# First attention of a transformer kernel: transposes in 64-row tiles, projections in 64-column tiles, a new order of the steps, and the slots written out

**Profiler page.** How to read it: one execution, slowest core, us unless ns; L and a number is a source line. 1 busy time by engine, 2 the same in 40 slices (tenths; PEclk the granted TensorE clock), 3 DMA queues, 4 the chain that set the end, 5 groups by cost and what they waited for, 6 DMA issues and landing times. The chain is left out here.

```text
span 933.2 us, 21526 instructions
## 1 busy us (share of the span) xinstructions
PE 789.5 (85%) x6366; PEld 587.0 (63%) x6366; DVE 663.4 (71%) x1986; ACT 588.5 (63%) x1784; POOL 527.3 (57%) x603
## 2 busy tenths in 40 slices
PE   5999999999989735982664789999999999998884
PEld 4777777777769735871551356666666666666664
DVE  5777777777776755553675577888888888887555
ACT  3688888888850103761441468888888888886660
POOL 4644444444442773326834867777777777775411
PEclk9999999999999856995785799999999999999998
DMA  8544444444400292431100000000000000000001
GB/s 223 186 156 152 152 152 152 152 152 152 152 27 1 61 311 64 113 96 46 43 12 0 1 1 2 1 2 2 1 2 1 1 2 2 1 2 2 12 2 34
DMA packets 61823, 61.28 MB, mean 66 GB/s; under 512 B 13244, under 2 KB 50607, under 8 KB 61615
## 3 DMA queue, kind: packets, MB, share of 16 engines
q1 hardware_dynamic: 59694, 56.10, 18.1%
q0 software_dynamic: 2048, 4.20, 1.6%
HBM read 17.55 MB, written 23.00 MB: 43 GB/s over the span
## 5 line engine op out<-in xcount | busy, mean ns | idle before, releaser
L643 POOL TENSOR_TENSOR scratch<-scratch 128x256 f32<-128x256 f32 (+1 forms) x128 | 105.7, 826 | 129.9 <-DVE scratch L1621 128.4
L1020 ACT ACTIVATE scratch<-psum,scratch 128x128 f32<-128x128 f32 x256 | 113.8, 458 | 49.2 <-DVE scratch L1968 47.4
L771 POOL TENSOR_TENSOR big<-big 128x512 f32<-128x512 f32 x64 | 81.2, 1269 | 70.1 <-DVE big L1949 70.1
L875 ACT ACTIVATE scratch<-psum,scratch 128x256 f32<-128x256 f32 x256 | 117.7, 478 | 2.9 <-DVE scratch L1639 2.8
L780 POOL TENSOR_TENSOR scratch<-scratch,mhalf 128x16 f32<-128x16 f32 x32 | 93.0, 2905 | 16.3 <-DVE scratch L1955 16.3
L1940 DVE TENSOR_REDUCE scratch<-big 128x8 f32<-128x512 f32 x64 | 43.7, 683 | 45.5 <-ACT big L994 45.3
L1125 PE MATMUL psum<-scratch 128*128 128x256 f32 x240 | 61.7, 380 | 0.0
L1632 DVE TENSOR_TENSOR psum<-psum,causal 128x512 f32<-128x512 f32 x64 | 44.8, 700 | 22.9 <-PE psum L1148 22.8
L1148 PE MATMUL psum<-scratch 64*128 64x128 f32 (+1 forms) x512 | 59.3, 350 | 0.0
L1169 PE MATMUL psum<-scratch 128*64 128x256 f32 (+1 forms) x512 | 55.7, 339 | 1.6 <-ACT scratch L884 1.6
L994 ACT ACTIVATE big<-psum 128x512 f32<-128x512 f32 x64 | 38.5, 602 | 29.0 <-PE psum L1392 28.9
(11 more groups left out here) (288 smaller groups left out, 2272.0 us busy)
## 6 DMA issues: line engine op xcount, KB each, us to landing
routed_in<-zfill SPq DMA_DIRECT2D x64, 256.0 KB, 2.1
scratch<-w_qkv SPq DMA_DIRECT2D x60, 193.0 KB, 2.2
scratch<-xT SPq DMA_DIRECT2D x60, 128.0 KB, 2.1
scratch<-routed_in SPq DMA_DIRECT2D x47, 64.0 KB, 1.9
routed_out<-scratch SPq DMA_DIRECT2D x23, 128.0 KB, 1.9
big<-in_L_ffn_W SPq DMA_DIRECT2D x1, 2048.0 KB, 8.7
stream<-in_L_attn_resid_pre SPq DMA_DIRECT2D x4, 256.0 KB, 3.6
big<-in_L_ffn_b SPq DMA_DIRECT2D x1, 1024.0 KB, 11.9
```

Source lines behind the costliest of these rows:

```text
L643: pool.tensor_tensor(y, y, rs[s][:, t, :].unsqueeze(2).to_broadcast([P, 2, n]), ALU.mult).then_inc(b_p, 1)
L771: pool.tensor_tensor(qk[s][t][:, j * INNER:(j + 1) * INNER], t1[i % 2], t2[i % 2], ALU.add).then_inc(f_add, 1)
L875: last = act.activation(pr[s][:, t, h, :], scores_of(s)[:, h, t * S:(t + 1) * S], ACT.Exp, bias=nb[s][:, 2 * t + h:2 * t + h + 1], accum_o ...
L1020: last = act.activation(p1[k][:, h, t, :], bank(h)[:, t * P:(t + 1) * P], ACT.Exp, bias=nb1[k][:, h, t:t + 1], scale=rq8[s][:, t, 2 * a + ...
```

**Old kernel.**

| what | us |
|---|---|
| median of 3 runs | 933.12 (931.44 to 933.57) |
| profiled execution, span from first to last instruction | 933.2 |
| first attention's slots, first transpose to last copy of a result | 33.2 to 277.6 |

**Task.**

```python
x = _layernorm(resid_pre, ln1_w, ln1_b)                     # 8 x 256 x 128
q = jnp.einsum('hdk,bsd->bshk', W_Q, x) + b_Q               # 16 heads of 64
k = jnp.einsum('hdk,bsd->bshk', W_K, x) + b_K
v = jnp.einsum('hdk,bsd->bshk', W_V, x) + b_V
scores = jnp.einsum('bqhk,bphk->bhqp', q, k) / 8
scores = jnp.where(causal, scores, 0.0)
pattern = softmax(scores, axis=-1)
z = jnp.einsum('bhqp,bphk->bqhk', pattern, v)
attn_out = jnp.einsum('bqhk,hkd->bqd', z, W_O) + b_O
```

**Change tried.**

`turn_probs` splits each 128x128 transpose into two of 64 rows; both halves stand in different halves of the array's rows, and a half's results of both heads go to one bank (rows 0 to 63 to bank 4, 64 to 127 to bank 5). `pt` becomes one tile for both heads, and each copy of `probs_out` writes every other 64 columns of it. `project` and `project_v` split their weights into two of 64 columns. The values go to the lower half of bank 7, beside the results of `values`. With that `project_v(g+2)` waits for `z_out(g)` in place of `probs_out(g)`, and `values(g)` also waits for `v_out(g+1)`, which was a wait of `turn_probs`. TensorE's order becomes turn, scores, values, project, project_v. ScalarE does the exponentials before `qk_out`; VectorE does `probs_out`, `mask_scores`, `z_out`, then the sums and maxima, then `v_out`; the maxima of a slot are taken one slot earlier than before. All slots are written out without a loop.

```diff
-        pt = [from_scratch(3 * P) for i in range(2)]
+        pt = from_scratch(2, 3, P)
...
-            full = (2, SLOTS - 6)
-            for g in range(-4, full[0]):
-                slot(g, g % 4, g // 4)
-            with eng.Fori(0, (full[1] - full[0]) // 4) as i:
-                for k in range(full[0], full[0] + 4):
-                    slot(i * 4 + k, k % 4, i + k // 4)
-            for g in range(full[1], SLOTS + 1):
+            for g in range(-4, SLOTS + 1):
                 slot(g, g % 4, g // 4)
...
-        def turned_bank(h):
-            return bank(4 + h)[:, 0:3 * P]
+        def turned_bank(r):
+            return bank(4 + r)[:, 0:3 * P].rearrange("p (b n) -> p b n", n=DH)
+
+        def turned_half(r):
+            return pt.rearrange("p h b n -> p (h b) n")[:, :, r * DH:(r + 1) * DH]
         def v_bank(t):
-            return bank(4 + t)[:, 3 * P:4 * P]
+            return bank(7)[:, t * P:(t + 1) * P]
```

ScalarE's order:

```diff
                 if slot_live(g): probs_out(g)
-                if slot_live(g + 4): qk_out(g + 4, r)
                 if slot_live(g + 2): expo(g + 2, s, 0)
                 if slot_live(g + 2): expo(g + 2, s, 1)
+                if slot_live(g + 4): qk_out(g + 4, r)
```

TensorE, `project`:

```diff
                 for j in range(2):
-                    mm = pe.matmul(bank(6)[:, j * S:(j + 1) * S], w[:, j * P:(j + 1) * P], x,
-                                   start=True, stop=True)
+                    for h in range(2):
+                        o = j * P + h * DH
+                        mm = pe.matmul(bank(6)[h * DH:(h + 1) * DH, j * S:(j + 1) * S], w[:, o:o + DH], x,
+                                       start=True, stop=True, skip_group_check=True)
```

TensorE, `project_v`:

```diff
                 if later(g - 1):
-                    pe.wait_ge(b_pt0, g - 1)
-                    pe.wait_ge(b_pt1, g - 1)
+                    pe.wait_ge(b_zsb, g - 1)
...
                 for t in range(TB):
-                    mm = pe.matmul(v_bank(t), rows_of_slot(g, r)[:, t * P:(t + 1) * P], weights_of(g, r)[:, 2 * P:3 * P],
-                                   start=True, stop=True, skip_group_check=True)
+                    for u in range(2):
+                        o = t * P + u * DH
+                        mm = pe.matmul(v_bank(t)[u * DH:(u + 1) * DH, :], rows_of_slot(g, r)[:, o:o + DH],
+                                       weights_of(g, r)[:, 2 * P:3 * P], start=True, stop=True, skip_group_check=True)
```

TensorE, `turn_probs`:

```diff
-            def turn_probs(g, s, h):
+            def turn_probs(g, s):
                 pe.wait_ge(b_p, g * 2 + 2)
-                pe.wait_ge(b_vsb, min(g + 2, SLOTS) if isinstance(g, int) else g + 2)
-                for kt in range(TB):
-                    for t in range(kt, TB):
-                        mm = pe.transpose(turned_bank(h)[:, (kt + t) * P:(kt + t + 1) * P],
-                                          pr[s][:, t, h, kt * P:(kt + 1) * P], ident[:])
-                mm.then_inc((b_t0, b_t1)[h], 1)
+                for h in range(2):
+                    for kt in range(TB):
+                        for t in range(kt, TB):
+                            for r in range(2):
+                                rows = slice(r * DH, (r + 1) * DH)
+                                mm = pe.transpose(turned_bank(r)[:, h * 3 + kt + t, :],
+                                                  pr[s][rows, t, h, kt * P:(kt + 1) * P], ident[rows, rows])
+                                if h == 1 and kt == TB - 1:
+                                    mm.then_inc((b_t0, b_t1)[r], 1)
```

TensorE, `values` and the order:

```diff
                 pe.wait_ge(b_pt0, g + 1)
                 pe.wait_ge(b_pt1, g + 1)
+                pe.wait_ge(b_vsb, min(g + 2, SLOTS) if isinstance(g, int) else g + 2)
...
-                if slot_live(g): turn_probs(g, s, 0)
-                if slot_live(g): turn_probs(g, s, 1)
+                if slot_live(g): turn_probs(g, s)
+                if slot_live(g + 3): scores(g + 3, 1 - s)
+                if slot_live(g): values(g, r)
                 if slot_live(g + 4): project(g + 4, r, q + 1)
...
                 if slot_live(g + 2): project_v(g + 2, (r + 2) % 4)
-                if slot_live(g + 3): scores(g + 3, 1 - s)
-                if slot_live(g): values(g, r)
```

VectorE's order:

```diff
-                if slot_live(g - 1): z_out(g - 1)
-                if slot_live(g + 1): inverse_sums(g + 1, 1 - s, 0)
                 if slot_live(g): probs_out(g)
-                if slot_live(g + 2): neg_max(g + 2, s, 0)
-                if slot_live(g + 1): inverse_sums(g + 1, 1 - s, 1)
-                if slot_live(g + 2): neg_max(g + 2, s, 1)
+                if slot_live(g + 3): mask_scores(g + 3, 1 - s)
+                if slot_live(g): z_out(g)
+                if slot_live(g + 2): inverse_sums(g + 2, s, 0)
+                if slot_live(g + 3): neg_max(g + 3, 1 - s, 0)
+                if slot_live(g + 3): neg_max(g + 3, 1 - s, 1)
+                if slot_live(g + 2): inverse_sums(g + 2, s, 1)
...
                 if slot_live(g + 2): v_out(g + 2, (r + 2) % 4)
-                if slot_live(g + 3): mask_scores(g + 3, 1 - s)
```

More of the change, by code:

```diff
@@ L883, in probs_out @@
                     act.wait_ge(b_z, g)
-                act.activation(pt[0][:], turned_bank(0), ACT.Copy).then_inc(b_pt0, 1)
+                act.activation(turned_half(0), turned_bank(0), ACT.Copy).then_inc(b_pt0, 1)
             def slot(g, r, q):
@@ L1169, in values @@
                         mm = pe.matmul(bank(7)[h * 64:(h + 1) * 64, S + kt * P:2 * S], vS[r][:, kt, h * 64:(h + 1) * 64],
-                                       pt[h][:, kt * S:kt * S + (TB - kt) * P], start=(kt == 0), stop=(kt == TB - 1),
+                                       pt[:, h, 2 * kt:kt + TB, :].rearrange("p b n -> p (b n)"),
+                                       start=(kt == 0), stop=(kt == TB - 1),
                                        skip_group_check=True)
@@ L1626, in probs_out @@
                     dve.wait_ge(b_z, g)
-                dve.tensor_copy(pt[1][:], turned_bank(1)).then_inc(b_pt1, 1)
+                dve.tensor_copy(turned_half(1), turned_bank(1)).then_inc(b_pt1, 1)
             def mask_scores(g, s):
@@ L1645, in v_out @@
                     dve.wait_ge(b_z, g - 3)
-                dve.tensor_copy(vS[r][:], psum[:, 4:6, 3 * P:4 * P]).then_inc(b_vsb, 1)
+                dve.tensor_copy(vS[r][:], bank(7)[:, 0:S].rearrange("p (t n) -> p t n", t=TB)).then_inc(b_vsb, 1)
             def slot(g, r, q):
                 s = r % 2
-                if slot_live(g - 1): z_out(g - 1)
-                if slot_live(g + 1): inverse_sums(g + 1, 1 - s, 0)
                 if slot_live(g): probs_out(g)
-                if slot_live(g + 2): neg_max(g + 2, s, 0)
-                if slot_live(g + 1): inverse_sums(g + 1, 1 - s, 1)
-                if slot_live(g + 2): neg_max(g + 2, s, 1)
+                if slot_live(g + 3): mask_scores(g + 3, 1 - s)
[4 more added lines that the diff above has]
+                if slot_live(g + 2): inverse_sums(g + 2, s, 1)
                 if isinstance(g, int) and g == -2:
```

**Effect.** Change in run time: -2.3%.

The changed kernel takes 911.64 us (median of four runs, 910.57 to 912.28) against 933.1 us for the kernel before in the same comparison: ratio 0.9771, 95% interval 0.9758 to 0.9785. The forecast was 910.1 us. The profiled execution took 911.55 us and spans 909.8 us, so the time is the span and 1.75 us. By that offset the profiled execution of before, with its span of 933.2 us, was about 1.8 us slower than the median. So the span of before and its median are two different quantities, and that both read about 933 is a coincidence: the sentences ahead of the prediction and in it that take one for the other are wrong by that much. The forecast is not moved by it, as the sum set against the median of 933.1 gives 910.0. Medians and ratios leave out two executions, one of full_turn (1301.82 us) and one of order_only (1299.04), which ran at a granted clock of 0.555.

A forecast was written before the change was run, and what follows sets the result against it. Bound by TensorE's work and an equally long loop through VectorE's copy; 60 x (3.865 - 3.52) = 20.7, plus 0.4 at the start and 2.0 at the end, gives 23.1: 933.2 to 910.1 us, range 905 to 916.

The forecast's parts named there:

- The loop through `qk_out`: Scores, values, project, then ScalarE's `qk_out`, which releases the next scores: sets the slot at 3.52 us.
- Turn: TensorE's half transposes run side by side as six pairs of 0.06 us, costing 0.35 us.
- Rival B: Transpose halves don't overlap or their weights load late: turn 0.65 to 0.71, slot about 3.64, 917.7 us; chance 0.14.
- TensorE's own sum: TensorE's steps in one slot plus two changes of shape at 0.15 each: 3.24 us.
- C: Column-tile weights don't load under a running matmul: project pays about 0.054 for each of four pairs, 923.3 us; chance 0.05.
- D: Project's column halves run one after the other: project 1.73, loop 4.39, 962.3 us; chance 0.05.
- Rival A: VectorE's loop through values, 3.36 to 3.49 us, decides the slot: 902.9 us at 3.40; chance 0.17.
- Covers: Spare time before waits bind: 0.15 us for the copies of `probs_out`, 0.2 for ScalarE ahead of `qk_out`.
- No loop: Writing out all slots removes the ends of the loop's passes, 1.4 us in all.
- Rival E: The new instruction stream is not read in time, by 0.35 us a slot: about 933 us; chance 0.03.
- SyncE, "nothing": SyncE's transfers wait for steps that finish early enough and DMA is at 0.42, so no cost.
- The end: From turn(60) to the end of the stage: 10.5 us in place of 12.53, a gain of 2.0.

The follow-up runs named there:

- full_turn: The changed kernel with its transposes undone: six whole 128x128 transposes, one head to a bank; 926.40 us.
- order_only: The changed kernel with whole transposes and whole projections, keeping the new order, the waits, v in bank 7 and written-out slots; 929.42 us.
- no_q: The changed kernel without the query copy of `qk_out` from slot 2 on, leaving out part of the computation; 903.65 us.
- short_v: The changed kernel with VectorE's value copy cut to one column of each 128 from slot 4 on; 910.82 us.
- early_project: The changed kernel with both projections ahead of values, v back in banks 4 and 5, `z_out` a slot later, SyncE's fills behind the staging; 900.97 us.
- after_again: The changed kernel once more, nothing edited, for a second profile; 912.01 us.
- The tiles alone: The changed kernel's tiles and written-out slots with the step order, waits and bank of v of the kernel before; 919.36 us.

**Why the prediction was right, point by point.**

**The loop through `qk_out`** was the main term: 3.52 forecast, 3.53 measured. Here no_q shows that it sets the slot, and short_v that VectorE's loop does not. Inside it small errors cancel: from the end of `qk_out` to values 0.97 was forecast (0.07 + 0.10 + 0.65 + 0.15) and 0.90 measured, values to project 0.65 and 0.70, project until ScalarE sees it 1.06 and 1.09.

**Turn** was 0.35. From the first pair of half transposes to the last it is 0.36, and 0.40 until the next line can start. Rival B is out. full_turn's 3.77 is not its price (3.64): whole transposes add a change of shape to scores that B does not have, about 0.15. What unpaired halves would have cost, no run shows.

**TensorE's own sum** was 3.24 and is 3.37 (early_project). Of the 0.13, 0.05 is turn, 0.06 project (0.92 for 0.86) and 0.03 the change of shape behind scores (0.83 less 0.65 is 0.18, priced at 0.15); the one from values to the transposes is 0.14, as priced, and `project_v` to values, without a change, is a bare 0.43. The Trainium skill, TensorEngine Tiling (Array Packing), Key Properties, says that a change of the tiling mode drains TensorE. The rows agree: the gaps stand where the mode changes. By the sum of 3.37 TensorE has some 0.16 of the slot idle ahead of scores, where 0.28 was forecast; no row names a releaser for so short a gap, but scores start 0.05 behind the end of `qk_out`.

**Rivals C and D** are out. Project's eight matmuls take 0.87 (196.12 to 196.99), so its halves overlap and its loads lie under running matmuls. With the price of C, an estimate of 0.054 for each of four pairs, it would have been about 1.08. The Trainium skill, TensorE: Matmul & The Clock Gate, Part 3, lets a weight load overlap running matmuls only where it goes to another group of rows; the row disagrees.

**Rival A** did not decide, by 0.11 us: its loop is 3.42 in no_q.

**Covers.** VectorE's copy of the turned probabilities ends at 198.74, 0.07 is its release, and values start at 198.95: 0.14 where 0.15 was forecast. ScalarE waits 0.28 ahead of `qk_out` (0.2 forecast).

**No loop:** 1.4 forecast, 1.4 measured in the stage. Rival E is out but for the one late `z_out`, some 0.15 us in the whole stage.

**SyncE, "nothing":** wrong in the profiled execution by 1.85 us, right in the second profile of the same kernel. The cost is one of chance, seen in one profile of thirteen; 0 to 2 us for it should have stood in the range.

**The end** is the step that failed: turn(60) to the last `z_out` is 258.45 - 246.94 = 11.5, not 10.5. The prediction timed it by the last exponentials alone. They start 4.46 us after turn(60), a little earlier than counted (0.63 + 4.05), but from there to the end it is 258.45 - 251.40 = 7.05 us, where 6.19 - 0.36 = 5.83 was counted: the last turn comes 4.41 us after them, where it came 3.30 after them before. When scores and project run out, nothing hides the copies and `z_out` any more; TensorE's timeline of the last slots shows it waiting for both, for `z_out` by the wait that `project_v` got with the change:

```profile
251.40 0.47 ACT L873 ACTIVATE scratch<-psum,scratch 128x256 f32<-128x256 f32 x1
...
253.10 0.66 PE L1139 MATMUL psum<-scratch 128*64 128x128 f32 x8 [0.52 <-DVE big L1621]
...
255.00 0.87 PE L1175 MATMUL psum<-scratch 128*64 128x256 f32 x8 [0.73 <-DVE scratch L1633]
```

**The sum.** The stage was to fall by 22.7 us and fell by 20.9 (244.4 to 223.6 in after_again): 1.0 is the end and 0.9 the 0.015 us a slot (0.15 of it the one late `z_out`). The start was to give 0.4 and gave 0.1 in one profile and 0.8 in the other. Stage and start together give 21.0 to 21.7, and the medians differ by 21.5. So the forecast of 910.1 lies 1.5 under the median, within what it missed in the stage. The two spans differ by 23.4 only because the rest of the kernel came out 4 us shorter, which at least in part is its own variation, and because this outweighs the accidental wait; the statement that later stages would only be shifted can't be tested closer than that with these profiles.

**What to carry to other kernels.**

When an engine is busy all the time and a dependency loop is as long as its work, moving the loop's wait alone gives almost nothing: the order alone gave 1 us. The tiles alone, which shorten the engine's work and the loop together, gave 13, and both 19.5. Add up each loop that goes through the step to be moved, row by row, before and after; the longest such sum forecast the slot here within 0.01 us, and the next longest (3.42, then TensorE's 3.37) said what the next edit could bring. And profile an unchanged kernel twice before explaining a wait that occurs once.

**What the runs showed of the hardware that was not expected.**

A whole tile between column tiles costs 0.10 us in the gap ahead of it (0.80 for 0.70) and 0.08 more until its result is seen (1.17 for 1.09), though project streams as fast in either shape (0.86 in rows 4, 0.87 in column halves). One DMA issue on SyncE took 0.43 us in one execution and 2.76 in another of the same kernel, and what was queued behind it left later. Written-out slots, some 60 in place of a loop of four, are as long as slots inside a pass (3.842 us), where the last slot of a pass took 3.95; once in the stage VectorE starts a step 0.35 late.
